# Bank-wise hand-over of transposed probabilities, the negated maximum on ScalarE, and 16-row swaps by transfer, in a four-stage transformer kernel

### What does this kernel compute?

```python
proj = x @ W_qkv                                   # 32 query heads, 8 key/value heads of 64
q, k, v = jnp.split(proj, (NQ * HD, (NQ + NKV) * HD), axis=-1)
def _apply_rope(x, cos, sin):
    x1, x2 = jnp.split(x, 2, axis=-1)
    return jnp.concatenate([x1 * cos + x2 * sin, -x1 * sin + x2 * cos], axis=-1)
q = _apply_rope(q.reshape(B, L, NKV, QM, HD), cos, sin)
k = _apply_rope(k.reshape(B, L, NKV, HD), cos, sin)
attn = jnp.einsum('bqhmd,bkhd->bhmqk', q, k) * sm_scale
attn = jnp.where((q_pos >= k_pos) & (q_pos < k_pos + SW), -jnp.inf, attn)
sink = jnp.broadcast_to(s[:, :, :, None, None], attn.shape[:-1] + (1,))
w = jax.nn.softmax(jnp.concatenate([attn, sink], axis=-1), axis=-1)[..., :-1]
out = jnp.einsum('bhmqk,bkhd->bqhmd', w, v).reshape(B, L, NQ * HD)
return out @ W_out
```

### What was edited?

T's two banks get separate hand-overs: TensorE reports each bank, ScalarE copies and VectorE subtracts one bank of 512 columns at a time, and TensorE waits for each bank. VectorE's combination of the maximum with the sink goes to two small activations on ScalarE at the head of each step, the second dependent on the first; the sink's exponential reads the first one's result. The rotation's 16-row swaps leave VectorE: SyncE issues eight transfers of 16 rows for each block, in line with the stacking transfers. The selection bits are taken with a constant operand in place of a broadcast tile, and on VectorE b_pT_lo comes before the split of v.

```diff
+            def swap(block_index):
+
+                sp.wait_ge(rope_in, block_index + 1)
+                for i in range(P // 16):
+                    to, of = slice(16 * i, 16 * i + 16), slice(16 * (i ^ 1), 16 * (i ^ 1) + 16)
+                    sp.dma_start(rope_s[to, :], rope_x[of, :]).then_inc(rope_sh, 16)
...
+                swap(NBLOCK * u + 2)
                 if before:
                     sp.wait_ge(s_ready, STEPS * u)
                     stand(s, sp)
                 stack_queries(NBLOCK * u + 2, 1)
+                swap(NBLOCK * u + 3)
...
                 sp.dma_start(idx[:], s.idx_d[u + 1]).then_inc(idx_in, 16)
+                swap(NBLOCK * u + 4)
...
-                if before or st > 3:
-                    pe.wait_ge(t_lo, j)
                 for i in range(2):
                     kt = 2 * c + i
+                    if before or st > 3:
+                        pe.wait_ge(t_lo, 2 * j - 1 + i)
                     for t in range(QT):
                         last = nc.tensor.transpose(s.T[:, i, P * t:P * (t + 1)],
                                                    probs[:, head % 2, t, P * kt:P * (kt + 1)], s.ident[:])
-                last.then_inc(t_ready, 1)
+                    last.then_inc(t_ready, 1)
...
-                pe.wait_ge(t_lo, j + 1)
                 par = b % 2 if st >= 3 else (b + 1) % 2
                 for i in range(2):
+                    pe.wait_ge(t_lo, 2 * j + 1 + i)
...
-                pool.wait_ge(rope_sh, r + 1)
+                pool.wait_ge(rope_sh, P * (r + 1))
...
+            def negated_maximum(g, b, st):
+
+                m = STEPS * (B * g + b) + st - 1
+                h, c = divmod(st - 1, 2)
+                two = slice(2 * c, 2 * c + 2)
+                if st == 1 and b == 0:
+                    act.wait_ge(sink_done, g + 1)
+                act.wait_ge(mx_done, m + 1)
+                nc.scalar.activation(over[:, h % 2, two], mx[:, (st - 1) % 2, :], ACT.Relu,
+                                     bias=nsink_g[:, h % GQ:h % GQ + 1], scale=SCALE).then_inc(over_done, 1)
+                act.wait_ge(over_done, m + 1)
+                nc.scalar.activation(nm[:, h % 2, two], over[:, h % 2, two], ACT.Identity,
+                                     bias=nsink_g[:, h % GQ:h % GQ + 1], scale=-1.0).then_inc(nm_ready, 1)
...
-                    if h == 0:
-                        act.wait_ge(sink_done, 2 * g + 2)
-                    nc.scalar.activation(es[:, h % 2, :], nm[:, h % 2, :], ACT.Exp,
-                                         bias=sink_g[:, h % GQ:h % GQ + 1]).then_inc(es_done, 1)
+                    nc.scalar.activation(es[:, h % 2, :], over[:, h % 2, :], ACT.Exp, scale=-1.0).then_inc(es_done, 1)
...
+                    if this if st >= 1 else before:
+                        negated_maximum(g, b, st)
...
-                        act.wait_ge(t_ready, j + 1)
-                        nc.scalar.copy(pT[0][:], s.T[:]).then_inc(t_hi, 1)
+                        for i in range(2):
+                            act.wait_ge(t_ready, 2 * j + 1 + i)
+                            nc.scalar.copy(pT[0][:, i, :], s.T[:, i, :]).then_inc(t_hi, 1)
...
-                nc.vector.tensor_tensor(bit0[:, b % 2, :], word, ones_of[:, 0:1].to_broadcast([P, LC]),
-                                        ALU.bitwise_and).then_inc(bit0_done, 1)
+                nc.vector.tensor_scalar(bit0[:, b % 2, :], word, 1, None, ALU.bitwise_and).then_inc(bit0_done, 1)
...
-                nc.vector.tensor_tensor(bit[i][:], word, ones_of[:, i:i + 1].to_broadcast([P, LC]),
-                                        ALU.bitwise_and).then_inc(bit_done, 1)
+                nc.vector.tensor_scalar(bit[i][:], word, 1 << i, None, ALU.bitwise_and).then_inc(bit_done, 1)
...
-            def maximum(g, b, st, before):
-                u = B * g + b
-                n = STEPS * u + st
-                h, c = divmod(st, 2)
+            def maximum(g, b, st):
+                n = STEPS * (B * g + b) + st
                 dve.wait_ge(s_ready, n + 1)
                 nc.vector.reduce_max(mx[:, st % 2, :], s.S[:, 2 * (st % 2):2 * (st % 2) + 2, :], AX.X).then_inc(mx_done, 1)
-                if c == 0 and (before or h >= 2):
-                    dve.wait_ge(es_done, GQ * u + h - 1)
-                dve.wait_ge(mx_done, n + 1)
-                nc.vector.scalar_tensor_tensor(nm[:, h % 2, 2 * c:2 * c + 2], mx[:, st % 2, :], -SCALE,
-                                               nsink_g[:, h:h + 1].to_broadcast([P, 2]),
-                                               ALU.mult, ALU.min).then_inc(nm_ready, 1)
...
-            def rope_swap(r, rows):
-                dve.wait_ge(rope_in, r + 1)
-                stand(s, dve)
-                nc.vector.stream_shuffle(rope_s[rows, :], rope_x[rows, :], SWAP16).then_inc(rope_sh, 1)
...
-                    if st == 0 and b == 0 and this:
-                        nc.vector.tensor_scalar(nsink_g[:], sink[:, bass.ds(GQ * g, GQ)], -1.0, None,
-                                                ALU.mult).then_inc(sink_done, 1)
-                        dve.wait_ge(sink_done, 2 * g + 1)
-                    if st == 1 and b == 0 and this:
-                        if before:
-                            dve.wait_ge(es_done, GQ * u)
-                            stand(s, dve)
-                        nc.vector.tensor_copy(sink_g[:], sink[:, bass.ds(GQ * g, GQ)]).then_inc(sink_done, 1)
                     if st % 2 and (this if st >= 5 else before):
                         add_halves(g, b, st)
+                    if this if st >= 3 else before:
+                        for i in range(2):
+                            dve.wait_ge(t_hi, 2 * (STEPS * u + st - 3) + 1 + i)
+                            nc.vector.tensor_tensor(pT[1][:, i, :], s.T[:, i, :], pT[0][:, i, :].bitcast(F32),
+                                                    ALU.subtract).then_inc(t_lo, 1)
                     if st == 3 and this:
                         v_split(u + 1, (b + 1) % 2)
-                    if this if st >= 3 else before:
-                        dve.wait_ge(t_hi, STEPS * u + st - 2)
-                        nc.vector.tensor_tensor(pT[1][:], s.T[:], pT[0][:].bitcast(F32), ALU.subtract).then_inc(t_lo, 1)
                     if st in (5, 6, 7) and before:
                         add_output(u - 1, b - 1, {5: 0, 6: 1, 7: 3}[st])
                     if this:
-                        maximum(g, b, st, before)
+                        maximum(g, b, st)
+                    if st == 0 and b == 0 and this:
+                        if before:
+                            dve.wait_ge(nm_ready, STEPS * u)
+                            stand(s, dve)
+                        nc.vector.tensor_scalar(nsink_g[:], sink[:, bass.ds(GQ * g, GQ)], -1.0, None,
+                                                ALU.mult).then_inc(sink_done, 1)
...
-                    if st == 0 and this:
-                        rope_swap(NBLOCK * u + 2, full)
-                    if st == 0 and before:
...
                     if st == 2:
-                        rope_swap(NBLOCK * u + 3, half)
                         select(u, 1)
...
                     if st == 4:
-                        rope_swap(NBLOCK * u + 4, full)
                         select(u, 2)
```

More of the change, by code:

```diff
@@ L145 @@
 CAND_ORDER = (4, 5, 6, 7, 0, 1, 2, 3)
-SWAP16 = [(j + 16) % 32 for j in range(32)]
 def head_of(s, lag):
@@ L179, in first_attention @@
         sink = sb("b_sink", [P, NKV * GQ])
-        sink_g = sb("b_sink_g", [P, GQ])
+        over = sb("b_over", [P, 2, QT])
         nsink_g = sb("b_nsink_g", [P, GQ])
@@ L192, in first_attention @@
         bit = {i: sb(f"b_bit{i}", [P, LC], U16) for i in (1, 2, 3)}
-        ones_of = sb("b_ones_of", [P, 4], U16)
         wsel = sb("b_wsel", [P, LC])
@@ L219, in first_attention @@
         mx_done = sem("b_mx_done")
+        over_done = sem("b_over_done")
         nm_ready = sem("b_nm_ready")
@@ L238, in first_attention @@
         lut_diff = sem("b_lut_diff")
-        ones_set = sem("b_ones_set")
         bit0_done = sem("b_bit0_done")
@@ L306, in _ @@
             sp.dma_start(idx[:], s.idx_d[0]).then_inc(idx_in, 16)
+            swap(0)
             stack_keys(0, 0)
+            swap(1)
             stack_queries(1, 0)
@@ L639, in exponentials @@
                 if c == 0 and (before or h >= 2):
-                    act.wait_ge(t_ready, 2 * (GQ * u + h) - 2)
+                    act.wait_ge(t_ready, 4 * (GQ * u + h) - 4)
                     act.wait_ge(den_done, GQ * u + h - 1)
@@ L805, in unit @@
                 u = B * g + b
-                full, half = slice(0, P), slice(0, HD)
                 for st in range(STEPS):
-                    if st == 0 and b == 0 and this:
-                        nc.vector.tensor_scalar(nsink_g[:], sink[:, bass.ds(GQ * g, GQ)], -1.0, None,
-                                                ALU.mult).then_inc(sink_done, 1)
-                        dve.wait_ge(sink_done, 2 * g + 1)
```

(11 more changed lines are left out.)

### What did one profiled run look like?

The page is one execution under the profiler, slowest core; times in us unless marked ns, Lnnn a source line. Parts: engine busy times, 40 slices in busy tenths (PEclk is TensorE's granted clock), DMA queues, the critical chain, the costliest instruction groups (busy, mean ns, idle before and its releaser), DMA issues. The chain is left out here.

```text
span 3056.3 us, 41536 instructions
## 1 busy us (share of the span) xinstructions
PE 2610.5 (85%) x12524; PEld 1982.8 (65%) x12524; DVE 2216.6 (73%) x3814; ACT 1483.9 (49%) x2993; POOL 1160.5 (38%) x993
## 2 busy tenths in 40 slices
PE   4889888888888888888871999994799999699998
PEld 3666666666666666666651777773567767488886
DVE  3889988889888888888873667766567676435443
ACT  2555555655555555555542333322466666443322
POOL 3565655656556565565640000000000000044443
PEclk8999999999999999999985999997889999799999
DMA  3211212112121121211213111113000000020000
GB/s 106 56 46 49 61 49 56 46 50 61 48 56 46 50 61 48 56 46 50 60 35 119 42 42 47 47 45 119 1 1 1 1 0 1 25 58 14 0 14 28
DMA packets 91833, 132.88 MB, mean 43 GB/s; under 512 B 11744, under 2 KB 49120, under 8 KB 90720
## 3 DMA queue, kind: packets, MB, share of 16 engines
q1 hardware_dynamic: 91616, 130.29, 15.5%
HBM read 59.86 MB, written 19.01 MB: 26 GB/s over the span
## 5 line engine op out<-in xcount | busy, mean ns | idle before, releaser
L676 ACT CAST b_pT_hi<-T 128x1024 fp32r<-128x1024 f32 x256 | 259.8, 1015 | 326.0 <-PE T L448 325.8
L823 DVE TENSOR_TENSOR b_pT_lo<-T,b_pT_hi 128x1024 fp32r<-128x1024 f32 x256 | 311.8, 1218 | 68.6 <-ACT b_pT_hi L676 64.1
L645 ACT ACTIVATE b_probs<-S,b_nm 128x512 f32<-128x512 f32 x512 | 348.4, 691 | 0.0
L756 DVE TENSOR_REDUCE b_mx<-S 128x2 f32<-128x1024 f32 x256 | 311.2, 1216 | 44.8 <-PE S L434 44.8
L465 PE MATMUL O<-b_pT_hi,b_v 128*128 128x512 f32 x512 | 220.6, 431 | 95.8 <-DVE b_pT_lo L823 95.7
L448 PE MATMUL T<-ident,b_probs 128*128 128x128 f32 x2048 | 279.9, 282 | 25.4 <-issue 15.6
L448 PEld LDWEIGHTS T<-ident,b_probs 128*128 128x128 f32 x2048 | 249.2, 146 | 70.4 <-issue 21.4
L500 POOL TENSOR_TENSOR b_rope_x<-b_rope_x,b_cos 128x512 f32<-128x512 f32 (+1 forms) x98 | 161.6, 1649 | 213.1 <-DVE b_rope_s L794 212.9
L465 PE MATMUL O<-b_pT_lo,b_v 128*128 128x512 f32 x512 | 208.9, 408 | 0.0
L465 PEld LDWEIGHTS O<-b_pT_hi,b_v 128*128 128x128 f32 x512 | 99.4, 194 | 153.1 <-issue 97.4
L328 PE MATMUL M<-xT_hi,b_wq_hi 128*128 128x512 f32 x392 | 167.4, 427 | 26.0 <-POOL b_wq_lo L543 11.7
(11 more groups left out here) (232 smaller groups left out, 7517.6 us busy)
## 6 DMA issues: line engine op xcount, KB each, us to landing
b_qs<-b_rope_h SPq DMA_DIRECT2D x130, 128.0 KB, 2.3
b_qs<-b_rope_l SPq DMA_DIRECT2D x130, 128.0 KB, 2.3
d_q_raw<-in_w_ternary SPq DMA_DIRECT2D x96, 128.0 KB, 2.1
b_idx<-in_idx SPq DMA_DIRECT2D x33, 260.0 KB, 2.7
b_kh<-b_rope_h SPq DMA_DIRECT2D x66, 128.0 KB, 2.3
b_kl<-b_rope_l SPq DMA_DIRECT2D x66, 128.0 KB, 2.3
w<-b_wsel SPq DMA_DIRECT2D x32, 260.0 KB, 2.1
c_raw<-w SPq DMA_DIRECT2D x13, 640.0 KB, 3.8
```

Source lines behind the costliest of these rows:

```text
L645: last = nc.scalar.activation(probs[:, h % 2, t, :], s.S[:, 2 * ((st - 1) % 2) + i, :], ACT.Exp, bias=nm[:, h % 2, t:t + 1], scale=SCALE, ...
L676: nc.scalar.copy(pT[0][:], s.T[:]).then_inc(t_hi, 1)
L756: nc.vector.reduce_max(mx[:, st % 2, :], s.S[:, 2 * (st % 2):2 * (st % 2) + 2, :], AX.X).then_inc(mx_done, 1)
L823: nc.vector.tensor_tensor(pT[1][:], s.T[:], pT[0][:].bitcast(F32), ALU.subtract).then_inc(t_lo, 1)
```

### How long did it take before?

| | |
|---|---|
| time before, median of 3 | 3054.79 us (3050.57 to 3062.28) |
| the profiled execution | 3058.13 us, span 3056.3 us |
| busy, whole span | PE 85%, DVE 73%, ACT 49%, POOL 38% |
| mean of an instruction | b_pT_hi (L676) 1015 ns; b_pT_lo (L823) 1218 ns; maximum (L756) 1216 ns |
| stacking transfers, 128 KB each as listed | 2.3 us from issue to landing |

### Faster or slower?

Slower: a run takes 10.0% more time than it did.

The changed kernel takes 3363.76 us, the median of 4 runs (3358.79 to 3369.48), against 3058.44 us for the kernel before in the same comparison: a ratio of 1.1002, 95% interval 1.0975 to 1.1028. It is slower by 305 us. That is the forecast direction, but outside the stated range, above its upper end of 3330 us.

What follows compares the result with a forecast made beforehand. In the first attention TensorE and VectorE were each about 88% busy, TensorE's 187 us idle being all to regain. 11.5 us lost less 5.5 gave 6 us a unit, times 32 about 190: 3245 from 3055; predicted 3240, range 3060 to 3330.

Steps and rivals of the forecast that it cites:

- this path: First attention: later swapped rows lengthen ScalarE's wait before its split, holding b_pT_hi back; about 4.5 us should reach TensorE.
- Issue and landing: Eight transfers replacing the shuffle: up to 4.8 us of issues plus about 2 us landing, rows some 5 to 6 us later.
- What reaches TensorE: Per attention unit: 4.5 us from the first block, 4 the second, 3 the third and next scores, 11.5 us lost.
- less 5.5 us of idle time that these stalls swallow or the lighter VectorE removes: TensorE in the first attention: 5.5 us subtracted from the 11.5 us lost, leaving 6 us a unit.
- the relief of VectorE alone: First attention: shuffles and small combination removed, bank-wise hand-over shortening the b_pT_lo wait; 3 to 5 us a unit.
- The other side: Swaps cost 2 to 3 us, ScalarE's slack takes them, VectorE's relief counts fully: about 2960 us; faster 0.16.

### Why was the prediction right in direction and wrong in size?

- **Main cause.** The change is slower because the rows swapped by eight transfers come about 7 us later than from VectorE's shuffle, mostly because SyncE issues the eight transfers of a block one after another in 5.0 us. ScalarE, whose list has the split of the rotated block ahead of the next hand-over, waits for them and holds back VectorE and TensorE. With the shuffle put back alone in the changed kernel the time falls from 3363.8 to 2966.3 us, by 397 us; with the transfers alone in the old kernel it rises from 3056.6 to 3418.1 us. With one transfer of the same bytes in place of eight it is 3072.2 us, so 292 of the 397 us are the further issues, and 106 us what a single transfer costs already. The prediction named this path, and it was right.
- **Issue and landing.** The prediction took 0.60 us an issue, up to 4.8 us, and about 2 us of landing, and said 5 to 6 us late. The issues took 4.99 us. The rotation began 7.95 us after the rows were ready, against 1.0 us with the shuffle: 7 us late. The part left out was the queue itself: 1.5 us of it passes before the first block's first swap is issued, behind the store of selected weights that waits for VectorE.
- **What reaches TensorE.** The prediction counted 4.5 us for the first block, 4 for the second (its swaps queue behind the first one's stacking) and 3 for the third with the next unit's scores, 11.5 us in all. Measured by the kernels: 397 us over 32 units, 12.4 us, in the changed kernel and 11.3 us in the old one. The sum was right, its terms were not: of the eight steps of a unit the two around the first block were 6.9 us longer in the changed kernel than with its shuffle put back, the two around the second 2.9 us and the last four, with the third, 2.2 us, so the first block's delay arrived almost in full and the others were counted too high. That the errors cancelled was luck. The second block's swaps did queue behind the first one's stacking, for 1.9 us.
- **The step that failed: "less 5.5 us of idle time that these stalls swallow or the lighter VectorE removes".** The 11.5 us were already given as what reaches TensorE after slack, so nothing was left for the stalls to swallow; it was taken off twice. The stalls did swallow some idle time, one step of the unit became 1.5 us shorter (7.3 to 5.85 us), but that is inside the measured 12 us. What could be subtracted was the relief of VectorE alone, put at 3 to 5 us a unit when taken by itself. It measured 2.8 us (90 us over 32 units, the changed kernel with the shuffle back against the kernel before), and only 1.7 us beside the transfers (3418.1 to 3363.8 us), perhaps because engines that wait for the rotation have little use for it. 11.3 - 1.7 = 9.6 us a unit, 307 us, is the measured loss; the prediction had 6 us and 190 us.
- **The other side.** The forecast's best case, 2960 us, was that a transfer of 16 rows issues in far less than 0.60 us, the swap costs 2 to 3 us and ScalarE's slack takes it. The issues took 0.62 us each. And slack does not take such a delay whole: with one transfer, whose rows came 2.8 us later than the shuffle's, the kernel took 3072 us against 2966 with the shuffle. Only the size of the relief, 3 us a unit, was about right: without the delay the kernel took 2966 us.
- **Not foreseen: the clock.** After TensorE's long wait the granted clock was 0.51 for the next 5 us (about 1.2 GHz), and 0.90 over the attention against 0.98 before. TensorE was busy 2686 us in the profiled execution against 2611 before, 75 us more. Filling part of two waits per unit with products by zero saved 32 us of that and no time (3380.7 us), and the step behind the first long wait takes 5.8 us against 5.6 with the shuffle. So nothing shows that the clock lengthened the kernel by much; its exact share stays open.

### What carries over to other kernels?

Price a transfer that replaces a compute instruction by its latency to the consumer (queue ahead of it, issues times their number, landing) and look at who stands in order behind that consumer; here 0.76 us of VectorE's time was traded for 7 us of latency, three times a unit. When a delay has been reduced by the slack it meets, don't reduce it again by the idle time of the engine at its end. A change of two independent halves is best timed by halves: here one gained 3% and the other lost 12%. And a sum that comes out right does not show that its terms are: time the steps one by one.

### What did the hardware show beyond expectation?

- An issue costs about the same whatever the rows: eight transfers of 16 rows took 4.99 us, four of 32 rows 2.47 us, and the stacking transfers of 64 rows 0.60 us each; one of 128 rows took 0.49 us. Landing was 2.0 us at 32 KB and 64 KB as listed, 2.8 us at 256 KB. The Trainium skill, "DMA: Bandwidth & Descriptors", in "Rules for kernel authors", advises one transfer of 128 partitions over two of disjoint halves. No run here has two halves; one against eight points the same way, 3072 us against 3364 us.
- The same VectorE instruction, a selection bit, took 0.40 us with GpSimd idle and 1.51 us beside one of its products. The selection bits are 128x520 uint16 taken with a constant; a bit in the changed kernel, while GpSimd waited (it began only at 824.06):

```profile
821.45 0.40 DVE L757 TENSOR_SCALAR b_bit<-b_idx 128x520 uint16<-128x520 uint16 x1
```

and one with the shuffle put back, and GpSimd's product beside it:

```profile
849.39 1.51 DVE L746 TENSOR_SCALAR b_bit<-b_idx 128x520 uint16<-128x520 uint16 x1
```

```profile
849.33 1.28 POOL L507 TENSOR_TENSOR b_rope_l<-b_rope_x,b_rope_h 64x512 fp32r<-64x512 f32 x1
```

The means of this group of instructions are 450 ns in the changed kernel and 1042 ns with the shuffle put back. It isn't so in every pair (one bit beside a selection candidate of GpSimd took 0.41 us), and no run isolates it.
